# Twelve instead of eight table lookups of the first quarter by products of marks

## The diff under test

In quarter 0 the fields 2, 3, 4 and 7 are no longer gathered, but found by marks: twelve fields instead of eight. The seven tables beyond the first five, the marks of quarter 0 and the new masked rows are held in the space of the products of quarter 0. Tables of 125 partitions are loaded as 112 and 13. The candidates come after the sixth weight product instead of the tenth. The first load of w2 is issued behind a small clearing by ScalarE; the marks of quarter 0 are made ahead of the masks; the ids to be spread over the partitions are filled up with zeros to 128 rows; the clearing of half of `diag` goes from VectorE to ScalarE; the sums of the new four fields are made first, those of the other eight after the first group.

```diff
-OF, NF, RP = 13, 9, 10
+OF, NF, RP = 2, 20, 10
-ROWS = {13: 1250, 14: 1000, ... 21: 1250}
+ROWS = {13: 1250, 14: 1000, ... 21: 1250, 2: 1250, 3: 1250, 4: 1000, 7: 1000}
+PIECES = {125: ((0, 112), (112, 125)), 100: ((0, 100),)}
+RUNS = ((13, 5), (19, 3), (2, 3), (7, 1))
-NS, NSV = 5, 3
+NS, NSV, NSU = 5, 3, 4
-WARM_LOADS, WARM_LISTS = 6, 10
+WARM_LOADS, WARM_LISTS = 8, 10
-FETCH_AT, LAY_AT = 10, 17
+FETCH_AT, LAY_AT = 6, 14
...
             for j, f in enumerate(SMALL):
-                n = ROWS[f] // RP
-                sp.dma_start(table_sb[0:n, j], tables[f].rearrange("(a b) k -> a (b k)", b=RP)).then_inc(tables_in, 16)
+                rows = tables[f].rearrange("(a b) k -> a (b k)", b=RP)
+                for a, b in PIECES[ROWS[f] // RP]:
+                    sp.dma_start(table_of(j)[a:b], rows[a:b]).then_inc(tables_in, 16)
...
             pe.wait_ge(small_cast, 1)
             for j, f in enumerate(marked(0)):
-                mm = nc.tensor.matmul(spread_ids(j), at(ident[0:NF], f - OF, (0, NA)), ids_small_f[:], start=True, stop=True)
+                mm = nc.tensor.matmul(spread_ids(j), at(ident[:], f - OF, (0, NA)), ids_small_f[:], start=True, stop=True)
...
             act.dma_start(w1_sb[:], w1).then_inc(w1_in, 16)
+            act.wait_ge(zero_made, 1)
+            clear(0, 0, P)
             w2_of(0)
-            act.wait_ge(zero_made, 1)
-            clear(0)
+            clear(0, P, CLEAR - P).then_inc(cleared, 1)
             w2_of(1)
...
             for l in range(F):
+                if l == FETCH_AT:
+                    clear(2).then_inc(cleared, 1)
+                    clear(3).then_inc(cleared, 1)
                 if l == LAY_AT:
...
-            marks_of(0)
-            nc.vector.memset(diag[:, 1], 0.0).then_inc(cleared, 1)
-            nc.vector.memset(at(prods[0], 2 * ONES, (2 * NP, SQ // 2), (1, 2)), 1.0)
-            dve.wait_ge(cleared, 3)
-            for i in range(2):
+            def ones_of(i):
+                dve.wait_ge(cleared, 2 * i + 2)
                 for g in range(NG):
                     last = nc.vector.memset(diag[g * SQ:(g + 1) * SQ, i, :, F, g], 1.0)
                 last.then_inc(ones_made, 1)
-            fetch(0)
+            ones_of(0)
+            fetch_masked(0)
+            fetch_sums(0, 0, masked_first, RUNS[2:])
+            dve.wait_ge(fetch_done, 1)
+            nc.vector.memset(at(prods[0], 2 * ONES, (2 * NP, SQ // 2), (1, 2)), 1.0)
             first_group(0)
+            fetch_sums(1, 0, masked_0, RUNS[:2])
             marks_of(1)
+            ones_of(1)
             second_group(0)
             last_group(0)
```

More of the change, by code:

```diff
@@ L19 @@
 M1, M2 = N1 // P, N2 // P
-OF, NF, RP = 13, 9, 10
-ROWS = {13: 1250, 14: 1000, 15: 1000, 16: 1250, 17: 1000, 19: 1250, 20: 1000, 21: 1250}
+OF, NF, RP = 2, 20, 10
+ROWS = {13: 1250, 14: 1000, 15: 1000, 16: 1250, 17: 1000, 19: 1250, 20: 1000, 21: 1250, 2: 1250, 3: 1250, 4: 1000, 7: 1000}
 SMALL = list(ROWS)
-NS, NSV = 5, 3
-NALL = NS + NSV
-WIDE = (0,)
-WARM_LOADS, WARM_LISTS = 6, 10
+PIECES = {125: ((0, 112), (112, 125)), 100: ((0, 100),)}
+RUNS = ((13, 5), (19, 3), (2, 3), (7, 1))
+NS, NSV, NSU = 5, 3, 4
+NALL = NS + NSV + NSU
+NMASK = NALL + NS * (NQ - 1)
+assert SMALL == [f + i for f, n in RUNS for i in range(n)] and len(SMALL) == NALL
+WARM_LOADS, WARM_LISTS = 8, 10
 NA = 125
-FETCH_AT, LAY_AT = 10, 17
+FETCH_AT, LAY_AT = 6, 14
 CLEAR = SQ * (F + 1) * NG // 2
@@ L45 @@
 assert sorted(ORDER) == list(range(F)) and all(FIRST[2] <= f < FIRST[2] + NA2 for f in SMALL[:NS])
-assert SMALL[:NS] == list(range(SMALL[0], SMALL[0] + NS)) and SMALL[NS:] == list(range(SMALL[NS], SMALL[NS] + NSV))
-assert FIRST[1] < SMALL[NS] and SMALL[-1] < FIRST[1] + NV
+assert all(FIRST[1] <= f < FIRST[1] + NV for f in SMALL[NS:NS + NSV]) and all(f < FIRST[0] + NU for f in SMALL[NS + NSV:])
 LIST1 = [0, 36, 72]
@@ L63, in marked @@
 def marked(q):
-    return SMALL[:NALL if q in WIDE else NS]
+    return SMALL[:NS if q else NALL]
 def until(q):
@@ L114, in build @@
         y_sb = early[0:1, :]
-        ids_small, ids_small_f = early[0:NF, 0:P].bitcast(I32), early[0:NF, P:2 * P]
+        ids_small, ids_small_f = early[0:NF, 0:P].bitcast(I32), early[:, P:2 * P]
         low_f, quot, quot_big, quot_rp = (
[L117 to L120, removed]
+            early[:, 2 * P + i * NMASK:2 * P + (i + 1) * NMASK] for i in range(4))
+        ids_row = [None, *(sb(f"ids_row{q}", [P, len(marked(q)) * P], I32) for q in range(1, NQ))]
+        prod_0 = sb("prod_0", [P, SQ * NP])
+        tables_0, hot_0, masked_u = 0, (NALL - NS) * RP * K, (NALL - NS) * RP * K + NALL * P
+        assert masked_u + NSU * RP * K <= SQ * NP
+        hot_first = prod_0[0:NA, hot_0:masked_u]
+        hot_of_quarter = [hot_first, *(r[0:NA].bitcast(F32) for r in ids_row[1:])]
         marks_sb = sb("marks_sb", [P, 2 + RP])
-        low_id = sb("low_id", [P, NF, NQ])
-        mask = sb("mask", [P, NF, NQ, RP])
-        table_sb = sb("table_sb", [NA, NALL, RP * K])
+        low_id = sb("low_id", [P, NMASK])
+        mask = sb("mask", [P, NMASK, RP])
+        table_sb = sb("table_sb", [NA, NS, RP * K])
         emb_t = sb("emb_t", [P, 2, NSLOT, SQ])
-        prod_0 = sb("prod_0", [P, SQ * NP])
-        v_or_prod_1 = sb("v_or_prod_1", [P, max(F * NCOL, SQ * NP + NALL * RP * K)])
+        v_or_prod_1 = sb("v_or_prod_1", [P, F * NCOL])
         vmat = v_or_prod_1[:]
@@ L139, in build @@
         wgt1 = sb("wgt1", [P, F + 1, P])
[L140 to L143, removed]
+        masked_0, masked_1, masked_2, masked_first = (
+            a[:, o:o + n * RP * K].rearrange("p (f b k) -> p f b k", f=n, b=RP) for a, o, n in (
+                (wgt1[:].rearrange("p a c -> p (a c)"), 0, NS + NSV), (emb_t[:].rearrange("p a f t -> p (a f t)"), 0, NS),
+                (v_or_prod_1, SQ * NP, NS), (prod_0, masked_u, NSU)))
         two_fields = sb("two_fields", [P, HALF2, P])
@@ L162, in build, with table_of @@
         w1_flat = w1_sb[:].rearrange("p a b -> p (a b)")
+        from_first_2 = w1_flat[0:NA, 0:NS * P]
+        def table_of(j):
+            o = tables_0 + (j - NS) * RP * K
+            return table_sb[:, j] if j < NS else prod_0[0:NA, o:o + RP * K]
         h1_sb = sb("h1_sb", [P, M1, P])
@@ L174, in build @@
         small_in = sem("small_in")
+        small_cleared = sem("small_cleared")
         small_cast = sem("small_cast")
@@ L257, in candidates @@
                 return bank[4 + j % 4][:, 0:RP * K]
-            return (bank[j] if j < NS else h1_bank)[:, 0:RP * K] if j <= NS else (z1_bank, z2_bank)[j - NS - 1][:, P:P + RP * K]
+            return bank[j][:, 0:RP * K]
         def h1_out(q, m):
@@ L285, in _ @@
             for q in range(1, NQ):
[L286 to L290, removed]
+                sp.dma_start(ids_row[q][:].rearrange("a (f s) -> a f s", f=NS),
+                             bass.AP(ids_of.tensor, ids_of.offset + (SMALL[0] - OF) * B + q * P,
+                                     [[0, P], [B, NS], [1, P]])).then_inc(row_in[q], 16)
             sp.dma_start(wt1[:], w_top1[0:2 * P].rearrange("(c p) n -> p c n", p=P)).then_inc(mlp_in, 16)
@@ L332, in candidates_of @@
                 if q == 0:
-                    pe.wait_ge(tables_in, 16 * NALL)
+                    pe.wait_ge(tables_in, 16 * sum(len(PIECES[ROWS[f] // RP]) for f in SMALL))
                 pe.wait_ge(hot_ready, q + 1)
@@ L338, in candidates_of @@
                     pe.wait_ge(sum2_out, max(1, q - 1) * T2)
-                if q in WIDE and q > 1:
-                    pe.wait_ge(z2_ready, q - 1)
-                    pe.wait_ge(z1_ready, q - 1)
                 for j, f in enumerate(marked(q)):
@@ L345, in candidates_of @@
                     n = ROWS[f] // RP
-                    nc.tensor.matmul(candidates(q, j), hot_of_quarter[q][0:n, j * P:(j + 1) * P], table_sb[0:n, j],
+                    nc.tensor.matmul(candidates(q, j), hot_of_quarter[q][0:n, j * P:(j + 1) * P], table_of(j)[0:n],
                                      start=True, stop=True).then_inc(candidates_filled, 1)
@@ L464, in mlp_first @@
                     pe.wait_ge(h1_ready, q)
-                if q + 2 in WIDE:
-                    pe.wait_ge(masked_ready, until(q + 3))
                 for m in range(M1):
@@ L590, in lay_first @@
                 act.wait_ge(emb_turned, 3 * q + 2)
+                act.wait_ge(ones_made, 2)
                 lay(q, 0)
@@ L600, in w2_of, with clear @@
                 act.dma_start(w2_sb[:, ls], w2_t[:, ls]).then_inc(w2_in[c], 16)
+            def clear(i, o=0, n=CLEAR):
+                return nc.scalar.activation(at(diag[:], i * CLEAR + o, (1, n)), at(zero[:], 0, (0, n)), ACT.Copy)
             act.dma_start(w1_sb[:], w1).then_inc(w1_in, 16)
+            act.wait_ge(zero_made, 1)
+            clear(0, 0, P)
             w2_of(0)
-            def clear(i):
-                nc.scalar.activation(at(diag[:], i * CLEAR, (1, CLEAR)), at(zero[:], 0, (0, CLEAR)), ACT.Copy).then_inc(cleared, 1)
```

(93 more changed lines are left out.)

## What the kernel has to compute

```python
e = stack([tbl_f[ids[:, f]] for f in range(26)], axis=1)     # 512 x 26 x 32
x1 = einsum('bik,bjk,hij->bhk', e, e, W1) + b1               # 128 maps
x2 = einsum('bik,bjk,hij->bhk', x1, e, W2) + b2
z = concatenate([x1, x2], axis=1).sum(-1)                    # 512 x 256
h = relu(concatenate([z, dense_ctx], 1) @ W_top1 + b_top1)
y = relu(h @ W_top2 + b_top2) @ W_top3
```

## Baseline

| | before |
|---|---|
| median of 3 runs | 153.74 us (152.14 to 153.91) |
| the profiled execution, its own time | 150.92 us |
| its span in the trace | 149.1 us |
| PE busy | 135.1 us (91%) |
| DVE busy | 91.7 us (61%) |
| ACT busy | 83.6 us (56%) |
| POOL busy | 85.9 us (58%), 81 gathers |
| bytes moved by DMA | 8.81 MB |

### One profiled run, no edit

How to read it: one execution, slowest core, us unless ns; L and a number is a source line. 1 busy time by engine, 2 the same in 40 slices (tenths; PEclk the granted TensorE clock), 3 DMA queues, 4 the chain that set the end, 5 groups by cost and what they waited for, 6 DMA issues and landing times.

```text
span 149.1 us, 5517 instructions
## 1 busy us (share of the span) xinstructions
PE 135.1 (91%) x2404; PEld 117.3 (79%) x2404; DVE 91.7 (61%) x276; ACT 83.6 (56%) x183; POOL 85.9 (58%) x87
## 2 busy tenths in 40 slices
PE   5999799799786797999999998999999899999992
PEld 5866466367685666997989898799989799989991
DVE  2698499999999998999970953757048603000000
ACT  5716407989763429596453799045489844450031
POOL 1777777777779877877777778777774000000000
PEclk9999999999999999999999999999999999999999
DMA  4994455930111411100101411100151000040000
GB/s 152 314 268 130 118 104 101 262 85 12 18 18 24 99 22 24 13 13 13 15 15 18 103 36 24 17 17 15 17 115 24 9 7 4 4 103 12 9 4 1
DMA packets 9998, 8.81 MB, mean 59 GB/s; under 512 B 3173, under 2 KB 8661, under 8 KB 9974
## 3 DMA queue, kind: packets, MB, share of 16 engines
q1 hardware_dynamic: 6806, 5.07, 13.4%
q0 software_dynamic: 2592, 1.33, 7.4%
q10 hardware_dynamic: 576, 2.05, 3.9%
HBM read 6.67 MB, written 0.00 MB: 45 GB/s over the span
## 4 chain that ended last, share of the span: by engine, by line
PE 60%; SPq 14%; DMA 10%; ACT 10%; issue 4%; DVE 0%
PE bank L421 15%; PE bank L346 9%; PE bank L443 8%; SPq L305 8%; DMA table_sb<-in_tbl 7%; PE bank L405 7%; PE bank L371 5%; PE bank L492 4%; ACT diag L585 4%; ACT wgt L655 3%; DMA gram<-sums_raw 2%; SPq L300 2%; PE bank L469 2%; SPq L281 2%; PE bank L470 2%
## 5 line engine op out<-in xcount | busy, mean ns | idle before, releaser
L323 POOL DMA_INDIRECT emb<-in_tbl,idx x81 | 85.2, 1051 | 27.3 <-issue 24.4
L538 ACT ACTIVATE sums<-bank 128x432 f32<-128x432 f32 x32 | 17.0, 533 | 23.1 <-PE bank L421 23.1
L443 PE MATMUL bank<-sums,wgt 128*128 128x128 f32 x208 | 24.3, 277 | 1.6 <-ACT sums L538 0.8
L443 PEld LDWEIGHTS bank<-sums,wgt 128*128 128x128 f32 x208 | 23.5, 192 | 2.8 <-ACT sums L538 1.7
L585 ACT ACTIVATE diag<-emb_t 32x256 f32<-32x256 f32 (+1 forms) x48 | 24.1, 502 | 0.4
L371 PE MATMUL bank<-w_pairs,sums 128*128 128x352 f32 x52 | 18.0, 506 | 1.1 <-ACT v_or_prod L626 1.1
L626 ACT ACTIVATE v_or_prod<-bank 128x352 f32<-128x352 f32 x26 | 11.6, 465 | 12.0 <-PE bank L371 9.9
L421 PE MATMUL bank<-diag,prod 128*32 128x108 f32 x512 | 15.0, 263 | 2.4 <-issue 1.4
L748 DVE TENSOR_TENSOR v_or_prod<-v_or_prod 128x40 f32<-128x40 f32 (+18 forms) x71 | 16.8, 324 | 0.3
L371 PEld LDWEIGHTS bank<-w_pairs,sums 128*128 128x128 f32 x52 | 10.8, 211 | 7.8 <-issue 1.7
L793 DVE STREAM_TRANSPOSE emb_t<-emb 128x256 f32<-128x256 f32 (+3 forms) x24 | 8.0, 369 | 13.0 <-DMA emb<-in_tbl,idx 13.0
(11 more groups left out here) (99 smaller groups left out, 189.9 us busy)
## 6 DMA issues: line engine op xcount, KB each, us to landing
emb<-in_tbl,idx POOLq DMA_INDIRECT x81, 3.0
sums<-sums_raw SPq DMA_DIRECT2D x8, 160.0 KB
sums<-in_w_t ACTq DMA_DIRECT2D x2, 512.0 KB, 4.5
wt<-in_W_top SPq DMA_DIRECT2D x2, 512.0 KB, 8.6
ids_row<-in_ids_of SPq DMA_DIRECT2D x3, 312.5 KB
sums<-in_w_t ACTq DMA_DIRECT2D x1, 640.0 KB, 7.9
gram<-sums_raw SPq DMA_DIRECT2D x40, 8.0 KB
table_sb<-in_tbl SPq DMA_DIRECT2D x4, 156.2 KB
```

What stands on the lines that cost most here:

```text
L323: nc.gpsimd.indirect_dma_start(out=emb[:, q, f * K:(f + 1) * K], out_offset=None, in_=tables[ORDER[f]], in_offset=bass.IndirectOffsetOnAxi ...
L443: nc.tensor.matmul(z2_bank[:, 0:P], wgt1[:, l, :], sums1[:, l, :], start=(l == 0), stop=False)
L538: nc.scalar.activation(sums1[:, :, n * G1 * NG:(n + 1) * G1 * NG].rearrange("p l (t g) -> p l t g", g=NG), sum1_banks[n % 3][:, 0:G1 * W1] ...
```

## Measured

The edit cost 4.5% of the run time.

| | before | after |
|---|---|---|
| median | 153.66 us (150.66 to 153.91, 5 runs) | 159.34 us (156.98 to 159.51, 5 runs) |
| ratio, 95% interval | | 1.045 [1.037, 1.053] |
| span of the profiled execution | 149.1 us | 156.9 us |
| first candidate product | 17.58 us | 18.15 us |
| first list of products | 38.88 us | 47.12 us |

The change makes the kernel slower by 4.5%. In the profiled executions the first list starts 8.24 us later and the rest takes as long as before (span less start of the list), so in these two executions the loss lies wholly ahead of that list. The ratio leaves disturbed executions out, so it needn't equal the quotient of the medians.

A forecast was written before the change was run, and what follows sets the result against it. The prediction took TensorE's path to the first list as the bound: +3.6 us of added work, less 2.2 us for an earlier landing, gives +1.4 us, less about 0.3 us for gathers: 154.8 us, range 152.0 to 157.8.

The forecast's parts named there:

- The tables would land 2.2 us earlier: Table loads ahead of the candidates: landing near 15.3 us instead of 17.5 us, 2.2 us earlier, through even pieces.
- transfers of 125 rows leave the engines idle: Table loads: 125 rows in even pieces should spread better over the queues, though tables grow from 1.14 to 1.72 MB.
- w2 would start later: Loads at the kernel's start: w2 starts later, counted among the reasons for the tables' earlier landing.
- A candidate was priced at 0.57 us: TensorE after the tables land: eight candidates take 4.58 us, 0.57 us each; four more add 2.3 us.
- 1.05 us of slack was taken off: TensorE ahead of the first list: of 4.7 us added, the 1.05 us slack is taken first, leaving +3.6 us.
- their full 2.4 us: TensorE ahead of the first list: 20 instead of 16 weight products left behind the candidates, +2.4 us.
- VectorE's row of work was put at 3.3 us more: VectorE ahead of the first list: its route grows by about 3.3 us, less than TensorE's.
- the 2.1 us forecast: VectorE's part of the added work: four more maskings of 0.53 us each.
- 1.3 were reckoned: VectorE's sums for the added fields: about half of the 2.68 us of sums again.
- Four more candidates at full clock are 2.3 us: TensorE's path to the first list: the change puts four more candidates on it, +2.3 us.
- the 0.3 us forecast: Last quarter, behind the first list: about 0.3 us less for gathers no longer close to the wire.
- The strongest way to the other side: Table loads landing no earlier than 17.5 us: +3.6 us or more, 157.4 us, over 2% slower; chance of slower 0.26.

## Afterwards

### Why the prediction was wrong

The forecast was 154.8 us, no change beyond 2%, in a range of 152.0 to 157.8 us. Measured were 159.34 us, slower by 4.5%.

**Main cause.** The four added tables put 0.58 MB more in front of the candidates. Loaded in pieces of 112 and 13 rows, twelve tables come in no earlier than eight whole ones did before (18.15 us against 17.58), so all that was added behind the landing falls upon the first list of products. With the four fields gathered again and all else kept, the kernel took 1.007 [1.002, 1.012] times the time before, instead of 1.045. With 1.18 MB of w2, the second layer's weights, moved out of the tables' way they landed at 13.97 us and the ratio was 1.013 [1.002, 1.024].

The first list came 8.24 us later in the trace: 0.57 us of landing; 5.28 us of candidates (9.86 less 4.58 us), of which four more at the forecast's 0.57 us are 2.3 us and the slow clock the other 3.0 us; and 2.39 us from the last candidate to the list (19.11 less 16.72 us).

- **The tables would land 2.2 us earlier: they landed 0.57 us later.** This is the step that failed most. (With the same loads and only TensorE's wait filled they landed at 19.41 us, so one landing is known to a microsecond or so.) The forecast saw rightly that transfers of 125 rows leave the engines idle: with the tables in one piece they landed at 22.81 us, the DMA share was 0.57 and the kernel took 164.09 us, 4.8 us more than with pieces. But once evenly spread, 1.5 times the bytes filled the engines (DMA share 1.05 where 0.42 was before), with w2 among them. That w2 would start later was wrong too: its loads are issued at 1.2 to 5.5 us after and were at 1.2 to 5.4 us before. The small clearing put ahead of it holds nothing back.
- **A candidate was priced at 0.57 us: it took 0.82 us.** The forecast didn't ask what TensorE does before the tables come. Behind six products instead of ten, it stood idle for 5.57 us, and its granted clock was 0.50 when the candidates began. With the wait filled up by 30 products of the identity the clock stayed at 1.00 and twelve candidates took 6.64 us instead of 9.86. Shown on the path: 3.2 us between first candidate and first list. Not shown in the kernel's time: that kernel took 157.68 us, 1.046 [1.038, 1.053] of the time before, so what the clock costs in the whole, net of the filling, stays open.
- **1.05 us of slack was taken off: there was none.** The forecast took the gap between TensorE's last filling and the list for TensorE's own slack. The list waited for ScalarE's last layings, and these stand in ScalarE's row of work behind the copies of the very products that were moved. The gap is the same after (1.08 us), and the moved products cost their full 2.4 us. With the wait filled and the candidates back behind ten products, the list came 1.14 us sooner after the first candidate than with them behind six, and the kernel, which also had ten fillings less, took 1.9 us less (155.77 against 157.68 us).
- **VectorE's row of work was put at 3.3 us more: it grew by 5.0 us.** From the first masking to the last turning it took 15.2 us before (18.49 to 33.69 us) and 20.25 us with the wait filled and the candidates behind ten products. The four maskings cost the 2.1 us forecast; the sums and copies of the four fields took 2.0 us where 1.3 were reckoned, and 0.5 us of filling `diag` with ones was moved into the row. The sum didn't suffer, since VectorE had slack: before, ScalarE took up its last turning 1.73 us late, and in the changed kernel still 1.2 us late. In the kernel with ten products it has none left and bounds the list, 24.60 us after the first candidate instead of 21.30. That this again is 3.3 us is chance: 5.0 less 1.7 us.
- **The rest held.** Four more candidates at full clock are 2.3 us (6.64 less 4.58 us measures 2.1). Behind the first list 109.8 us were measured against 110.2 before; over all profiled executions that part ranged from 109.5 to 111.5 us, so whether the four gathers less brought the 0.3 us forecast isn't shown.

The strongest way to the other side was named, the tables landing no earlier, and priced at 157.4 us. That is what came, at 159.34 us; what the price lacked was the slow clock and the slack that wasn't there.

### What to carry to other kernels

Before work is put behind a load, ask whether the load will still come when the work does: here the bytes of all loads in flight, on whatever queue, set the landing, and the half-idle engines of the kernel before (DMA share 0.42) were full (1.05) as soon as half as many bytes again came evenly spread. A wait is read from both ends: what TensorE has left to do before it decides at which clock it comes back (1.00 after 1.08 us without work, 0.50 after 5.57 us). And a gap before an instruction is slack of the engine only if what ends the gap doesn't itself follow from that engine's work.
